# Node table of a graph layer: scaling on two engines, rectified in the transposed eviction, bias moved to the edge sums, two buffers each

**Trace summary.** The page is one execution under the profiler, slowest core; times in us unless marked ns, Lnnn a source line. Parts: engine busy times, 40 slices in busy tenths (PEclk is TensorE's granted clock), DMA queues, the critical chain, the costliest instruction groups (busy, mean ns, idle before and its releaser), DMA issues.

```text
span 2557.8 us, 43470 instructions
## 1 busy us (share of the span) xinstructions
PE 1810.7 (71%) x12227; PEld 1338.5 (52%) x12227; DVE 935.0 (37%) x2152; ACT 760.4 (30%) x1282; POOL 1784.0 (70%) x1950
## 2 busy tenths in 40 slices
PE   5666676666666676666666666666666499999996
PEld 4544444444444444444444454454444378888883
DVE  5422222222222222222222222222222378888886
ACT  5222222222222222222222222222222155555554
POOL 4777777777777777777777777777777545555542
PEclk8788878878888878888888878878887799999997
DMA  6545444445445454544545454445444467777751
GB/s 162 163 153 162 151 156 158 159 154 157 156 150 163 151 160 153 162 152 151 161 153 161 151 161 152 162 151 158 156 158 155 138 230 236 244 233 239 241 180 51
DMA packets 163477, 424.84 MB, mean 166 GB/s; under 512 B 33512, under 2 KB 53502, under 8 KB 163451
## 3 DMA queue, kind: packets, MB, share of 16 engines
q1 hardware_dynamic: 112972, 321.73, 35.6%
q0 software_dynamic: 50048, 102.50, 16.6%
q10 hardware_dynamic: 432, 0.33, 0.1%
HBM read 315.57 MB, written 108.86 MB: 166 GB/s over the span
## 4 chain that ended last, share of the span: by engine, by line
POOL 56%; issue 22%; PE 16%; DMA 1%; DVE 1%; POOLq 1%; SPq 1%; ACT 1%; DVEq 0%; ACTq 0%
POOL edge_buf L510 54%; PE ps L701 7%; PE ps L712 6%; PE ps L722 2%; POOL edge_buf L552 1%; POOL idx_now L506 1%; DMA p_table<-edge_buf 1%; PE ps L776 1%; POOLq L52 0%; PE ps L777 0%; DVE bn_mv L1040 0%; POOLq L506 0%; DVE edge_buf L937 0%; ACT edge_buf L911 0%; SPq L336 0%
## 5 line engine op out<-in xcount | busy, mean ns | idle before, releaser
L510 POOL DMA_INDIRECT edge_buf<-p_table,idx_now x1564 | 1486.1, 950 | 458.2 <-issue 443.0
L662 PEld LDWEIGHTS ps<-ident,edge_buf 128*128 128x128 f32 x3128 | 498.6, 238 | 1009.9 <-DMA edge_buf<-p_table,idx_now 975.1
L662 PE MATMUL ps<-ident,edge_buf 128*128 128x128 f32 x3128 | 555.8, 333 | 654.8 <-DMA edge_buf<-p_table,idx_now 654.7
L989 DVE BATCH_NORM_STATS2 stats<-edge_buf 128x512 f32 (+1 forms) x391 | 271.2, 694 | 1429.0 <-ACT edge_buf L843 1427.6
L843 ACT ACTIVATE edge_buf<-ps 128x512 f32<-128x512 f32 x391 | 233.4, 597 | 1493.4 <-PE ps L662 1493.4
L659 PE MATMUL ps<-edge_buf,wT 128*128 128x512 f32 (+1 forms) x782 | 546.6, 787 | 0.0
L552 POOL TENSOR_SCALAR edge_buf<-edge_buf,bn_k 128x1024 f32<-128x1024 f32 x196 | 233.7, 1193 | 214.7 <-PE ps L701 196.4
L650 PE MATMUL ps<-ident,edge_buf 128*128 128x128 f32 x1564 | 299.0, 326 | 0.6 <-DVE flag L977 0.6
L864 ACT ACTIVATE edge_buf<-ps,minus_one 128x1024 f32<-128x1024 f32 x196 | 218.2, 1113 | 209.3 <-PE ps L701 209.3
L1051 DVE SCALAR_TENSOR_TENSOR edge_buf<-edge_buf,ps 128x1024 f32<-128x1024 f32 x196 | 237.7, 1213 | 19.8 <-ACT edge_buf L864 11.2
L835 ACT ACTIVATE edge_buf<-ps 128x512 f32<-128x512 f32 x391 | 232.2, 594 | 28.4 <-PE ps L650 21.8
(11 more groups left out here) (86 smaller groups left out, 589.8 us busy)
## 6 DMA issues: line engine op xcount, KB each, us to landing
edge_buf<-in_edge_attr SPq DMA_DIRECT2D x130, 768.0 KB
z_edges<-edge_buf SPq DMA_DIRECT2D x130, 768.0 KB, 3.7
edge_buf<-z_edges SPq DMA_DIRECT2D x130, 768.0 KB, 4.3
edge_buf<-p_table,idx_now POOLq DMA_INDIRECT x1564, 2.6
p_table<-edge_buf SPq DMA_DIRECT2D x7, 448.0 KB, 3.0
agg<-inverse_counts SPq DMA_DIRECT2D x31, 101.0 KB, 4.7
out<-edge_buf SPq DMA_DIRECT2D x12, 256.0 KB, 2.3
x_sb<-in_x SPq DMA_DIRECT2D x1, 896.0 KB, 8.3
```

The source lines that it names most:

```text
L510: pool.indirect_dma_start(out=g_buf[0:rows, s, k * C:(k + 1) * C], out_offset=None, in_=p_dram[:, :], in_offset=bass.IndirectOffsetOnAxis( ...
L662: last = pe.matmul(bank[:, k * rows:(k + 1) * rows], g_buf[0:rows, s, k * C:(k + 1) * C], ident[0:rows, 0:rows], start=False, stop=(k == K ...
L989: dve.bn_stats(stats[:, ds(n, 1), :].rearrange("p n f -> p (n f)"), z_buf[:, s % EB, 0:K * rows]).then_inc(z_counted, 1)
```

**Starting point.**

| what | value |
|---|---|
| median of the runs | 2560.49 us |
| the profiled execution's own time | 2559.61 us |
| its span in the trace | 2557.8 us |
| busy: PE, DVE, ACT, POOL | 1810.7, 935.0, 760.4, 1784.0 us |
| chain that ended last | POOL 56%, issue 22%, PE 16% |
| statistics of a turn, VectorE (7 + 7 instructions) | 1.45 + 0.58 us |
| first transposes, first products, TensorE (at 10.89 and 14.58 us) | 2.69, 3.27 us |
| transposes at 42.00 us, products at 40.33 us, TensorE | 1.35, 1.83 us |
| eviction of a turn's transposes, ScalarE | 0.92 us |
| first turn's row factors ready, first scaling (ScalarE) | 10.25 us |
| the wait of GpSimd's first gathers for the last table store ends | 51.7 us |

**Computes.**

```python
h = jnp.maximum(_layernorm(x, axis=-1), 0.0)           # 6250 x 128
z = jnp.concatenate([h[src], edge_attr], axis=1) @ w1.T + b1   # 200000 x 128
z = elu(batchnorm(z, bn1_w, bn1_b))                    # statistics over all edges
agg = segment_sum(z, dst) / maximum(count(dst), 1)
y = jnp.concatenate([h, agg], axis=1) @ w2.T + b2
out = x + elu(batchnorm(y, bn2_w, bn2_b))
```

**Change tried.** ScalarE scales three tiles of a turn and VectorE four, without rectifying, into one of two `x_st`. TensorE transposes into one of two pairs of PSUM banks; ScalarE's eviction rectifies and writes straight into `hT`, from which the products are made. ScalarE evicts the products into one of two `p_st` without a bias. The transposes of the next turn stand ahead of this turn's products. `b1` is loaded as one column and added when ScalarE evicts the edge sums. VectorE waits for the vectors behind the table, the source indices are loaded behind `x`, and the first loads of edge attributes wait for the last transposes and no longer for the last store of the table. The turns are unrolled on all engines.

```diff
-        h_st = e_buf[:, 0:2, :].rearrange("p a b -> p (a b)")[:, 0:LT * P]
-        hT_st = e_buf[:, 2:4, :].rearrange("p a b -> p (a b)")[:, 0:LT * P]
-        p_st = e_buf[:, 4:6, :].rearrange("p a b -> p (a b)")[:, 0:LT * P]
+        x_st = [e_buf[:, b:b + 2, :].rearrange("p a b -> p (a b)")[:, 0:LT * P] for b in (0, 2)]
+        p_st = [z_buf[:, b:b + 2, :].rearrange("p a b -> p (a b)")[:, 0:LT * P] for b in (0, 2)]
...
+        tr_bank = [ps[:, b:b + 2, :].rearrange("p a b -> p (a b)")[:, 0:LT * P] for b in (0, 4)]
+        p_bank = [ps[:, b:b + 2, :].rearrange("p a b -> p (a b)")[:, 0:LT * P] for b in (2, 6)]
...
+        def scale_tiles(eng, it, tiles, scale):
+
+            eng.wait_ge(ln_ready, it + 1)
+            wait(eng, x_turned, it - 1)
+            for t in tiles:
+                tile = it * LT + t
+                scale(x_st[it % 2][:, t * P:(t + 1) * P], x_sb[:, tile, :], rstd[:, tile:tile + 1], ln_bias[:, tile:tile + 1])
...
 
             last_x = NT - 1
             load_x(0, LT, x_first)
-            sp.wait_ge(idx_cleared, 1)
-            load_indices(sp, src_raw, src, src_in)
             load_x(LT, 3 * LT, x_second)
             load_x(3 * LT, last_x, x_in)
             sp.wait_ge(x_cleared, 1)
             sp.dma_start(x_sb[0:N_LAST, last_x, :], x[last_x * P:N, :]).then_inc(x_in, 16)
             sp.wait_ge(idx_cleared, 2)
+            load_indices(sp, src_raw, src, src_in)
             load_indices(sp, dst_raw, dst, dst_in)
-            for i, v in enumerate((bn1_w, bn1_b, b2, bn2_w, bn2_b)):
+            for i, v in enumerate((bn1_w, bn1_b, b2, bn2_w, bn2_b, b1)):
                 sp.dma_start(vecs[:, i:i + 1], v.rearrange("(c o) -> c o", o=1)).then_inc(vec_in, 16)
 
             p_view = p_dram.rearrange("(n t p) c -> p n t c", p=P, t=LT)
-            def turn_a(it):
-                sp.wait_ge(p_added, it + 1)
-                sp.dma_start(p_view[:, ds(it, 1), :, :].rearrange("p n t c -> p (n t) c"),
-                             p_st.rearrange("p (t c) -> p t c", c=C)).then_inc(p_out, 16)
-            node_turns(sp, turn_a)
-            sp.wait_ge(p_out, 16 * LTURNS)
-            sp.wait_ge(hT_saved, LTURNS)
+
+            for it in range(LTURNS):
+                sp.wait_ge(p_kept, it + 1)
+                sp.dma_start(p_view[:, it, :, :], p_st[it % 2].rearrange("p (t c) -> p t c", c=C)).then_inc(p_out[it % 2], 16)
+            sp.wait_ge(x_turned, LTURNS)
...
-            pool.wait_ge(p_out, 16 * LTURNS)
+            for b in range(2):
+                pool.wait_ge(p_out[b], 16 * ((LTURNS + 1 - b) // 2))
...
-            tr_bank = ps[:, 0:2, :].rearrange("p a b -> p (a b)")
-            p_bank = ps[:, 2:4, :].rearrange("p a b -> p (a b)")
             pe.wait_ge(wT_ready, 2)
-            def turn_a(it):
-                wait(pe, hT_copied, it)
+            def turn_x(it):
+                pe.wait_ge(x_scaled, (it + 1) * ACT_TILES)
+                pe.wait_ge(x_scaled2, (it + 1) * (LT - ACT_TILES))
+                wait(pe, hT_kept, it - 1)
                 for t in range(LT):
-                    pe.wait_ge(h_ready, it * LT + t + 1)
-                    last = pe.transpose(tr_bank[:, t * P:(t + 1) * P], h_st[:, t * P:(t + 1) * P], ident[:, :])
-                last.then_inc(h_turned, 1)
-                pe.wait_ge(hT_copied, it + 1)
-                wait(pe, p_added, it)
+                    last = pe.transpose(tr_bank[it % 2][:, t * P:(t + 1) * P], x_st[it % 2][:, t * P:(t + 1) * P], ident[:, :])
+                last.then_inc(x_turned, 1)
+
+            def table(it):
+                pe.wait_ge(hT_kept, it + 1)
+                wait(pe, p_kept, it - 1)
                 for t in range(LT):
-                    last = pe.matmul(p_bank[:, t * P:(t + 1) * P], hT_st[:, t * P:(t + 1) * P], wT[:, 0, :], start=True, stop=True)
+                    tile = it * LT + t
+                    last = pe.matmul(p_bank[it % 2][:, t * P:(t + 1) * P], hT[:, tile * P:(tile + 1) * P], wT[:, 0, :], start=True, stop=True)
                 last.then_inc(p_product, 1)
-            node_turns(pe, turn_a)
+
+            turn_x(0)
+            for it in range(LTURNS):
+                if it + 1 < LTURNS:
+                    turn_x(it + 1)
+                table(it)
+            pe.wait_ge(p_kept, LTURNS - 1)
             turn_indices(src_f, idx_float, 1, 0)
             turn_indices(rel_f, rel_ready, BLK, BLK)
             turn_indices(dst_f, rel_ready, BLK, 2 * BLK)
             pe.wait_ge(span_step, 2)
             pe.wait_ge(idx_kept, 3 * BLK)
             pe.transpose(ps[0:1, 6, 0:P], dspan1[:, 0:1], ident[:, :]).then_inc(span_turned, 1)
-            pe.wait_ge(p_added, LTURNS)
+            pe.wait_ge(p_kept, LTURNS)
             pe.wait_ge(flag_ready, 1)
...
-            tr_bank = ps[:, 0:2, :].rearrange("p a b -> p (a b)")
-            def rectify(it):
-                act.wait_ge(ln_ready, it + 1)
-                wait(act, h_turned, it)
-                for t in range(LT):
-                    act.activation(h_st[:, t * P:(t + 1) * P], x_sb[:, ds(it * LT + t, 1), :].rearrange("p n c -> p (n c)"),
-                                   ACT.Relu, bias=ln_bias[:, ds(it * LT + t, 1)], scale=rstd[:, ds(it * LT + t, 1)]).then_inc(h_ready, 1)
-
-            def copy_hT(it):
-                act.wait_ge(h_turned, it + 1)
-                wait(act, p_product, it)
-                wait(act, hT_saved, it)
-                act.activation(hT_st, tr_bank[:, 0:LT * P], ACT.Copy).then_inc(hT_copied, 1)
-
-            def turn_a(it):
-                rectify(it)
-                copy_hT(it)
-
-            node_turns(act, turn_a)
+            def scale(out_, x_tile, factor, shift):
+                act.activation(out_, x_tile, ACT.Identity, bias=shift, scale=factor).then_inc(x_scaled, 1)
+
+            def keep_hT(it):
+                act.wait_ge(x_turned, it + 1)
+                act.activation(hT[:, it * LT * P:(it + 1) * LT * P], tr_bank[it % 2], ACT.Relu).then_inc(hT_kept, 1)
+
+            def keep_table(it):
+                act.wait_ge(p_product, it + 1)
+                wait(act, p_out[it % 2], 16 * (it // 2))
+                act.activation(p_st[it % 2], p_bank[it % 2], ACT.Copy).then_inc(p_kept, 1)
+
+            scale_tiles(act, 0, range(ACT_TILES), scale)
+            for it in range(LTURNS):
+                if it + 1 < LTURNS:
+                    scale_tiles(act, it + 1, range(ACT_TILES), scale)
+                keep_hT(it)
+                if it > 0:
+                    keep_table(it - 1)
+            keep_table(LTURNS - 1)
...
-                act.activation(z_buf[:, s % EB, 0:K * rows], z_bank[s % NPS][:, 0:K * rows], ACT.Copy).then_inc(z_saved, 1)
+                act.activation(z_buf[:, s % EB, 0:K * rows], z_bank[s % NPS][:, 0:K * rows], ACT.Identity,
+                               bias=vecs[:, 5:6]).then_inc(z_saved, 1)
...
+            act.wait_ge(vec_in, 16 * 6)
             edge_turns(act, turn_b)
...
-            def node_table(it):
-                dve.wait_ge(hT_copied, it + 1)
-                dve.tensor_copy(hT[:, ds(it * LT * P, LT * P)], hT_st).then_inc(hT_saved, 1)
-                dve.wait_ge(p_product, it + 1)
-                wait(dve, p_out, 16 * it)
-                dve.tensor_tensor(p_st.rearrange("p (t c) -> p t c", c=C), p_bank[:, 0:LT * P].rearrange("p (t c) -> p t c", c=C),
-                                  b1_rows[:, :].unsqueeze(1).to_broadcast([P, LT, C]), ALU.add).then_inc(p_added, 1)
+            def scale(out_, x_tile, factor, shift):
+                dve.tensor_scalar(out_, x_tile, factor, shift, ALU.mult, ALU.add).then_inc(x_scaled2, 1)
...
-            AHEAD = 3
-            dve.wait_ge(x_second, 16)
-            for it in range(1, AHEAD):
-                layer_statistics(it)
-            dve.wait_ge(x_in, 32)
-            layer_statistics(AHEAD)
-            dve.wait_ge(vec_in, 16 * 6)
             for it in range(LTURNS):
-                node_table(it)
-                if it + 1 + AHEAD < LTURNS:
-                    layer_statistics(it + 1 + AHEAD)
-                if it == AHEAD:
+                if it == 0:
+                    dve.wait_ge(x_second, 16)
+                if it == 2:
+                    dve.wait_ge(x_in, 32)
+                if it + 1 < LTURNS:
+                    layer_statistics(it + 1)
+                scale_tiles(dve, it, range(ACT_TILES, LT), scale)
+                if it == LTURNS - 3:
                     dve.wait_ge(src_in, 64)
                     dve.tensor_copy(src_f, src_raw).then_inc(idx_float, 1)
+            dve.wait_ge(vec_in, 16 * 6)
```

More of the change, by code:

```diff
@@ L45 @@
 LT = 7
+ACT_TILES = 3
 def wait(eng, sem, value):
@@ L123, in gnn_kernel @@
         wT = sb("wT", [P, 4, C])
-        b1_rows = sb("b1_rows", [P, C])
-        vecs = sb("vecs", [P, 5])
+        vecs = sb("vecs", [P, 6])
         x_sb = sb("x_sb", [P, NT, C])
@@ L212, in gnn_kernel @@
         ln_ready = sem("ln_ready")
[L213 to L216, removed]
+        x_scaled = sem("x_scaled")
```

(8 more changed lines are left out.)

**Outcome.** Faster: a run takes 0.62% less time than it did.

| | before | changed |
|---|---|---|
| median of the runs | 2561.65 us (2560.17 to 2564.64, 4 runs) | 2547.56 us (2545.39 to 2550.3, 4 runs) |
| ratio, 95% interval | | 0.9938 [0.9911, 0.9964] |
| the same in a later call | 2563.04 us (15 runs) | 2544.86 us (5 runs), 0.9934 [0.992, 0.9948] |

The change makes the kernel 14 to 18 us faster by the medians (14.1 and 18.2 us) and 16 to 17 us by the ratios, against 8.7 us forecast. The kernel before took between 2560.2 and 2568.6 us over all its runs; its profiled execution, 2559.61 us, was a quick one, so the spans of the two traces (2557.8 and 2544.8 us) show 13.0 us of the gain, not all of it. The head of the program gives 12.4 us of these 13.0 us, and the stretch from the first gather to the last 1.0 us; what follows took 0.3 us longer.

A forecast was written before the change was run, and what follows sets the result against it. The node table's single-staging-buffer chain bounded the front, and GpSimd's gathers carried the rest. The table landing near 43 instead of 51.7 us gave 8.7 us: 2560.5 - 8.7 = about 2552 us, range 2547.5 to 2556.5.

The forecast's parts named there:

- The main cause: Front of the program: each microsecond saved ahead of GpSimd's first gather comes off the end, if indices are ready; gain 8.7 us.
- the sum for the table's landing: Node table: start, turns, pipeline filling, slow first turns and end together; landing between 40.5 and 47 us, likeliest near 43.
- the bias: Moved into ScalarE's edge-sum eviction, off the path; feared to hold up gathers, giving 2563 us; chance of slower 0.03.
- a start at 10.3 us: Node table: the first turn begins at 10.3 us.
- seven turns of 3.1 to 3.4 us: Node table: seven turns of the changed pipeline, each taking 3.1 to 3.4 us.
- a filling of 3 us: Node table: 3 us to fill the pipeline, added to the turns.
- one to five us for slow first turns: Node table: one to five us added because the first turns are slow, with TensorE taking up to 6.0 us.
- 5 to 6 us of end: End of the node table: 2 to 3 us behind the last turn and 3.0 us for its store.
- The 6.0 us of the prediction: TensorE in the table's first turns: up to 6.0 us a turn, against 3.2 us at its faster pace.
- the wait for the small vectors: Held VectorE until 20.64 us ahead of the table; the change moves it behind the table, off the chain.
- the single staging buffer: Node table before: bias addition 1.10 us, store landing 3.0 us, then the next addition; stores 4.3 us apart.
- the new turn of every engine: Node table after: ScalarE 3.0 us, VectorE about 3 us, TensorE 3.2 us (1.35 and 1.83 us).

**Why the prediction had the side right and the size too small.**

The main cause was named rightly: the node table became ready earlier, and GpSimd's chain of gathers passes that on in full. The first gather moved from 52.10 to 39.74 us, 12.4 us. Holding it back to 51.61 us in the changed kernel cost 11 to 12 us, and in its trace the last gather started 12.7 and 13.0 us later than in the two traces of the changed kernel. In the later call the gain was 16.9 us by the ratio of 0.9934 [0.992, 0.9948]; it is this head start and about 4.6 us [2.3, 6.9] from the biased eviction of the edge sums, which added alone to the kernel before gave the ratio 0.9982. That the two add up so well is partly luck, with intervals of this width. The forecast of a gain of 8.7 us failed in two steps: the sum for the table's landing came out about 3.7 us too late, and the bias was put at nothing.

**The landing of the table, put near 43 us and not under 40.5 us: it landed at 39.3 us.** The prediction laid a start at 10.3 us, seven turns of 3.1 to 3.4 us, a filling of 3 us, one to five us for slow first turns and 5 to 6 us of end behind one another. These add up to 41 to 48 us, and it gave 40.5 to 47. The start was right (10.04 us), and so were the turns: between the first scaling and the last lie six, 10.04 to 29.13 us, 3.2 us each with VectorE's conversion of the indices inside. Two terms were not. Behind the last scaling's start, the seventh turn, the filling and the end were laid behind one another, 11.1 to 12.4 us; they overlapped, and took 10.2 us. And the one to five us for slow first turns were nothing in the chain.

TensorE did start slowly, with first transposes of 1.73 us and first products of 3.19 us against 0.97 and 1.73 us two turns on. (The 6.0 us of the prediction held transposes of 2.69 us, which ran at the pace of ScalarE's scalings, 2.80 us beside them.) ScalarE's first eviction of products waited 1.39 us for them, until 19.40 us. But VectorE, which set the turn with 3.01 us, never waited, and ScalarE, with 2.75 us a turn, caught up: at 29.13 us it stood waiting for the factors of the last turn. So the slow start cost nothing.

Against the kernel before, the first store started only 2.0 us earlier (20.34 instead of 22.32 us); the rest came from the six intervals up to the last store, 15.7 us together instead of 26.4 us. Also, `x` no longer stood behind the source indices: the second block's statistics started at 8.39 us, not at 11.30 us. No run put the indices back in front, so the worth of that alone is open, and so is that of the wait for the small vectors, which now stands behind the table.

**What bounded the table before.** The prediction named the single staging buffer, 4.3 us between stores. That was the last wait and not the only ring (a loop of steps that each wait for the one before and so set the turn): with two staging buffers and nothing else the ratio was 0.9993 [0.9983, 1.0002], since ScalarE's scalings and eviction came round every 4.03 us. The changed kernel has both shortened: it is back at 3.97 us a turn with one staging buffer (first gather 47.22 us, 2555.72 us), and at 4.28 us with all scaling on ScalarE (46.11 us, 2552.6 us). The prediction was right not to count the second staging buffer as a gain of its own, and to ask for the new turn of every engine. It put TensorE highest, at 3.2 us, on transposes of 1.35 us that were waiting for scalings; VectorE, put at about 3 us, was the one that set it.

**The bias, called off the path and feared as the way to a loss.** It is off the path, and it brought some 4 to 6 us. Without it the changed kernel took 2551.2 instead of 2544.86 us, with its first gather at the same time; added alone to the kernel before, it took 4.6 us off by the ratio and 3.7 us by the medians. So the program is faster with it, shown by a run in each direction.

How it does so is read from the traces, and is only in part shown. The eviction takes 687 ns instead of 597 ns, and VectorE's statistics and the comparison behind them (of destinations with a row of numbers) wait for it. A gather that starts up to 0.2 us behind the start of a comparison is lengthened, at most from 0.94 to 1.12 us. In the changed kernel the traces fit: without the bias 49 gathers took over 1.05 us, with it 27 and 30, and first gather to last took 1973.0 us against 1968.8 and 1968.7 us, 4.2 us less; by the pages the gathers together took 1488.6 us without the bias and 1484.6 us with it. The fourth gather of every twelve makes the difference. Without the bias the comparison nearest to it started as often just before it as behind it (median 0.00 us), and 34 of 110 such gathers were long; with the bias it started 0.16 and 0.11 us behind it, and 3 of 109 and 3 of 112 were. At the tenth gather it went the other way, with 2 long ones without the bias and 13 and 17 with it.

In the kernel before, the pair of traces shows less: 33 long gathers became 21, and first gather to last 1969.8 us became 1968.2 us, 1.6 us of the 4.8 us between the two spans. Some 2.9 us lie behind the last gather, where two traces of one and the same kernel, the changed one, differ by 1.8 us. The trace of the kernel before is of a quick execution, though (2559.61 us); with two staging buffers, the same eviction and an execution of 2566.78 us, 62 gathers were long and the stretch took 1976.3 us. So in the changed kernel the collisions account for the 4.1 us between the spans of the two traces of the later call (2546.8 and 2542.7 us); for the kernel before it stays open how much of the gain they are. What in the chip holds the gather is not shown.

The Trainium skill, in "ScalarE: Activation LUTs", section "What ACT_TABLE_LOAD costs", says that each `[128,1]` pointer operand adds about 93 ns to an ACTIVATE. By that rule, the trace agrees: 597 ns became 687 ns, 90 ns more.

The Trainium skill, in "SBUF — State Buffer", section "SBUF: two separate sides", says that VectorE and GpSimd share a pair of ports as an exclusive lock, that whichever starts first holds it for its whole instruction, and that GpSimd cannot write the descriptors of its own DMAs while VectorE runs an operation in a two-port mode. By that rule, the trace agrees in who comes first: a comparison that started 0.02 to 0.20 us ahead delays the gather, and one that starts behind it doesn't. It does not agree in the length, since a comparison holds a gather up only until 0.22 us from its start and not for its 0.35 us, and the comparison is not the kind of copy that the page names for descriptors.

**What to carry to other kernels.**

When a ring is taken off a chain, list the period of every other ring in the stage: here 4.3 us and 4.03 us stood side by side, removing the longer one alone brought nothing, and putting one back into the changed kernel took 7.5 or 6.4 us of its head start of 12.4 us. In a pipeline sum count the turns between the first and the last start of one named engine, and add what follows the last start once. Before a duration goes into such a sum, look whether the engine waited inside it. Where a chain of many like instructions carries the program, changes of 0.1 us on another engine can move its collisions with them; count the long ones among them in both traces before a small difference is called noise.

**What the runs showed of the hardware.**

- A gather that starts 0.02 to 0.10 us after a VectorE comparison (128x192, two inputs in SBUF, 0.35 us) takes 1.09 to 1.10 us on average instead of 0.94 us. Up to 0.20 us the lengthening is what is missing to 0.22 us from the comparison's start; beyond that, and for a comparison that starts after the gather, the gather takes 0.95 us.
- A longer ScalarE eviction (687 instead of 597 ns, 391 times) made the program 4.6 us faster, a ratio of 0.9982 [0.9973, 0.9991], though it is off the chain that ended last.
- The delay of 12 us at the head of a chain of 1,564 gathers came through with 12.7 and 13.0 us at its last gather, 1,970 us later, and with 11 to 12 us at the program's end.
